# Attention block on one core: group statistics of the next image by a DRAM round trip in place of two averaging matmuls

**Profiler page.** The page is one execution under the profiler, slowest core; times in us unless marked ns, Lnnn a source line. Parts: engine busy times, 40 slices in busy tenths (PEclk is TensorE's granted clock), DMA queues, the critical chain, the costliest instruction groups (busy, mean ns, idle before and its releaser), DMA issues.

```text
span 2150.9 us, 23339 instructions
## 1 busy us (share of the span) xinstructions
PE 2127.5 (99%) x9400; PEld 1761.4 (82%) x9400; DVE 1387.8 (65%) x1966; ACT 793.9 (37%) x1165; POOL 304.5 (14%) x117
## 2 busy tenths in 40 slices
PE   6999999999999999999999999999999999999999
PEld 5888888888888888888888888888888888888887
DVE  8574675747658476674756757477573765847555
ACT  3351524415244261433514335152441614326141
POOL 4111110101102011120111101111020111201110
PEclk8999999999999999999999999999999999999999
DMA  3101020010200102001010100102001020010101
GB/s 120 40 11 69 1 79 1 20 59 1 79 1 30 50 1 79 1 35 44 10 69 0 61 19 15 64 1 79 1 20 59 1 79 1 30 50 1 40 0 40
DMA packets 30491, 72.94 MB, mean 34 GB/s; under 512 B 3504, under 2 KB 3760, under 8 KB 30384
## 3 DMA queue, kind: packets, MB, share of 16 engines
q1 hardware_dynamic: 30384, 71.46, 9.1%
HBM read 37.89 MB, written 33.55 MB: 33 GB/s over the span
## 4 chain that ended last, share of the span: by engine, by line
PE 98%; DVE 1%; issue 0%; DMA 0%; SPq 0%; ACT 0%; DVEq 0%
PE ring L167 33%; PE ring L168 32%; PE ring L169 32%; DVE p_lo L465 0%; DVE stats L487 0%; DMA xs<-wq 0%; DVE xs L551 0%; DVE run_max L474 0%; PE small L201 0%; DVE g_lo L480 0%; PE small L197 0%; DVE h_lo L520 0%; SPq L136 0%; ACT p_hi L305 0%; DVE h_bias L515 0%
## 5 line engine op out<-in xcount | busy, mean ns | idle before, releaser
L167 PE MATMUL ring<-h_hi,tv_hi 128*128 128x512 f32 x1024 | 399.8, 390 | 0.0
L169 PE MATMUL ring<-h_hi,tv_lo 128*128 128x512 f32 x1024 | 398.6, 389 | 0.0
L168 PE MATMUL ring<-h_lo,tv_hi 128*128 128x512 f32 x1024 | 398.5, 389 | 0.0
L167 PE MATMUL ring<-p_hi,tv_hi 128*128 128x512 f32 x1024 | 398.3, 389 | 0.0
L168 PE MATMUL ring<-p_lo,tv_hi 128*128 128x512 f32 x1024 | 398.3, 389 | 0.0
L169 PE MATMUL ring<-p_hi,tv_lo 128*128 128x512 f32 x1024 | 398.3, 389 | 0.0
L365 ACT ACTIVATE tv_hi<-ring,t_bias 128x512 fp32r<-128x512 f32 x128 | 88.3, 690 | 667.5 <-PE ring L169 667.5
L344 ACT ACTIVATE stage<-ring,keybias 128x512 f32<-128x512 f32 x256 | 173.4, 684 | 282.8 <-PE ring L169 282.8
L349 ACT ACTIVATE stage<-stage 128x512 f32<-128x512 f32 x256 | 161.5, 631 | 200.8 <-DVE stage L613 200.8
L592 DVE SCALAR_TENSOR_TENSOR tv_lo<-ring,t_bias,tv_hi 128x512 fp32r<-128x512 f32 x128 | 95.8, 750 | 202.8 <-ACT tv_hi L365 202.8
L608 DVE TENSOR_TENSOR run_max<-run_max,stage 128x512 f32<-128x512 f32 x192 | 132.4, 690 | 144.9 <-ACT stage L344 143.2
(11 more groups left out here) (96 smaller groups left out, 2964.5 us busy)
## 6 DMA issues: line engine op xcount, KB each, us to landing
xs<-x_in SPq DMA_DIRECT2D x64, 512.0 KB, 5.8
out<-xs SPq DMA_DIRECT2D x128, 256.0 KB, 2.0
xs<-wk SPq DMA_DIRECT2D x4, 256.0 KB, 3.9
xs<-wq SPq DMA_DIRECT2D x4, 256.0 KB, 4.8
stage<-wv SPq DMA_DIRECT2D x4, 256.0 KB, 8.2
stage<-wo_t SPq DMA_DIRECT2D x4, 256.0 KB, 8.5
avg<-block_avg SPq DMA_DIRECT2D x1, 64.0 KB, 8.1
eye<-ident SPq DMA_DIRECT2D x1, 64.0 KB, 8.7
```

The lines of the kernel that those rows point to most:

```text
L167: nc.tensor.matmul(ps_out, st_hi, m_hi, start=first, stop=False)
L168: nc.tensor.matmul(ps_out, st_hi, m_lo, start=False, stop=False)
L169: return nc.tensor.matmul(ps_out, st_lo, m_hi, start=False, stop=last)
```

**Timings so far.**

- median of three runs: 2152.97 us (2152.78 to 2154.66)
- the profiled execution: its time, its span: 2152.89 us, 2150.9 us
- TensorE (PE) busy, matmuls: 2127.5 us (99%), 9400
- VectorE (DVE) busy: 1387.8 us (65%)
- ScalarE (ACT) / GpSimd (POOL) busy: 793.9 us (37%) / 304.5 us (14%)
- granted TensorE clock, mean: 0.997
- chain that ended last: PE 98%, DVE 1%
- DMA: 72.94 MB, mean 34 GB/s

**Computes.**

```python
# x: (16, 512, 32, 32) f32; 32 groups of 16 channels; N = 1024 positions
h = group_norm(x, gn_w, gn_b)                    # mean and variance of a group of 16 channels, eps 1e-5
qkv = einsum('oc,bcn->bon', qkv_w, h) + qkv_b
q, k, v = split(qkv, 3, axis=1)
attn = softmax(einsum('bnc,bcm->bnm', q.T, k) / sqrt(512), axis=-1)
o = einsum('bnm,bmc->bnc', attn, v.T).T
return x + (einsum('oc,bcn->bon', out_w, o) + out_b)
```

**Modification.** From image 1 on, TensorE no longer takes part in the group statistics (image 0 is as before). VectorE's per-channel statistics (128 partitions x 4 x 12 values) are stored to DRAM and loaded back with one group per partition (32 x 192 values). VectorE aggregates each group in one instruction, GpSimd raises the variance to -0.5 as before, on 32x1 values, VectorE spreads mean and factor over the 16 channels of the group, and a second store and load bring them back to one channel per partition. All four transfers are on SyncE's queue, ahead of the output stores of the image.

```diff
+            def group_stats(n):
+                sp.wait_ge(s_stats, (n + 1) * CT * NB)
+                sp.dma_start(stats_d.rearrange("(k p) e -> p k e", p=P),
+                             stats[:, :, :, :].rearrange("p k s e -> p k (s e)")).then_inc(s_stats_out, DMA)
+                sp.wait_ge(s_stats_out, n * DMA)
+                sp.dma_start(of_group[:, :], stats_d.rearrange("(g q) e -> g (q e)", g=GROUPS)).then_inc(s_stats_in, DMA)
+                sp.wait_ge(s_gstep, n * GSTEP)
+                sp.dma_start(pair_d.rearrange("(g q) e -> g q e", g=GROUPS), group_pair[:, :, :]).then_inc(s_pair_out, DMA)
+                sp.wait_ge(s_pair_out, n * DMA)
+                sp.dma_start(pair[:, :, :], pair_d.rearrange("(k p) e -> p k e", p=P)).then_inc(s_pair_in, DMA)
+
             for b in range(B):
                 par = b % 2
+                if b + 1 < B:
+                    group_stats(b + 1)
...
@@ score_units
-                    if nb == 1 and b + 1 < B and m == 4:
-                        group_mean(b + 1)
@@ v_units
-                    if b + 1 < B and m == 3:
-                        group_var(b + 1)
@@ scalar
-                    act.wait_ge(s_norm, (b + 1) * NORM + NORM)
+                    act.wait_ge(s_affine, (b + 1) * 3)
@@ gpsimd
-                    inverse_deviation(b + 1)
+                    pool.wait_ge(s_gstep, b * GSTEP + 2)
+                    nc.gpsimd.tensor_tensor(group_rstd[:, :], group_veps[:, :], minus_half[0:GROUPS, 0:1],
+                                            ALU.pow).then_inc(s_grstd, 1)
@@ vector
+            def group_variance(n):
+                at = (n - 1) * GSTEP
+                dve.wait_ge(s_stats_in, n * DMA)
+                nc.vector.bn_aggr(group_mv[:, :], of_group[:, :]).then_inc(s_gstep, 1)
+                dve.wait_ge(s_gstep, at + 1)
+                nc.vector.tensor_scalar(group_veps[:, :], group_mv[:, 1:2], EPS, None, ALU.add).then_inc(s_gstep, 1)
+
+            def group_spread(n):
+
+                channels = [GROUPS, C // GROUPS]
+                dve.wait_ge(s_grstd, n)
+                nc.vector.tensor_copy(group_pair[:, :, 0], group_mv[:, 0:1].to_broadcast(channels)).then_inc(s_gstep, 1)
+                nc.vector.tensor_copy(group_pair[:, :, 1], group_rstd[:, 0:1].to_broadcast(channels)).then_inc(s_gstep, 1)
+
+            def affine_pair(n):
+                at = (n - 1) * 3
+                dve.wait_ge(s_pair_in, n * DMA)
+                nc.vector.tensor_tensor(h_scale[:, :], pair[:, :, 1], col[:, GW:GW + CT], ALU.mult).then_inc(s_affine, 1)
...
@@ vector, scores of image b
                     stats_part(b + 1, 7)
-                    stats_close(b + 1)
                 for m in range(MT):
                     subtract_max(b, 0, m)
...
                     if more and m == 5:
-                        about_mean(b + 1)
+                        group_variance(b + 1)
...
                     if more and m == 2:
-                        variance(b + 1)
-                    if more and m == 6:
-                        affine(b + 1)
+                        group_spread(b + 1)
+                    if more and m == 7:
+                        affine_pair(b + 1)
```

More of the change, by code:

```diff
@@ L62, in attention_kernel @@
         mv = sb("mv", [P, CT, 2])
+        of_group = sb("of_group", [GROUPS, C // GROUPS * NB * 6])
+        group_mv, group_veps, group_rstd = (sb(n, [GROUPS, k]) for n, k in
+                                            (("group_mv", 2), ("group_veps", 1), ("group_rstd", 1)))
+        group_pair = sb("group_pair", [GROUPS, C // GROUPS, 2])
+        pair = sb("pair", [P, CT, 2])
+        stats_d = nc.dram_tensor("stats_d", (C, NB * 6), FP32).ap()
+        pair_d = nc.dram_tensor("pair_d", (C, 2), FP32).ap()
         gmean, dmean, spread, veps, rstd, h_scale, shift, h_bias, minus_half = (
@@ L108, in attention_kernel @@
         s_stats, s_aggr = sem("stats_done"), sem("channel_stats_done")
+        s_stats_out, s_stats_in = sem("stats_in_dram"), sem("stats_by_group")
+        s_affine = sem("affine_step")
+        s_gstep, s_grstd = sem("group_step"), sem("group_rstd_done")
+        s_pair_out, s_pair_in = sem("pairs_in_dram"), sem("pairs_spread")
         s_mean, s_var = sem("group_mean_done"), sem("group_var_done")
@@ L123, in attention_kernel @@
         s_carrier = sem("wait_carrier")
-        NORM = 8
+        NORM, GSTEP = 8, 4
         def lone_wait(eng, which, count):
@@ L655, in add_input @@
                                                ALU.add).then_inc(s_result, 1)
+            def group_variance(n):
[13 more added lines that the diff above has]
+                nc.vector.tensor_tensor(h_scale[:, :], pair[:, :, 1], col[:, GW:GW + CT], ALU.mult).then_inc(s_affine, 1)
+                dve.wait_ge(s_affine, at + 1)
+                nc.vector.tensor_tensor(shift[:, :], h_scale[:, :], pair[:, :, 0], ALU.mult).then_inc(s_affine, 1)
+                dve.wait_ge(s_affine, at + 2)
+                nc.vector.tensor_tensor(h_bias[:, :], col[:, GB:GB + CT], shift[:, :], ALU.subtract).then_inc(s_affine, 1)
             for b in range(B):
```

**Outcome.** About level: a run takes 0.42% less time than it did.

The changed kernel took 2143.92 us (six runs, 2142.77 to 2147.64) beside 2153.59 us of the kernel before (six runs, 2151.29 to 2154.74): ratio 0.9958, 95% interval 0.9948 to 0.9969, 9.7 us less. In a second comparison, among the experiments, it was 2145.08 beside 2152.85 us, ratio 0.9961 (0.9949 to 0.9974), 7.8 us less. Forecast were 2145.6 us, in a range of 2144.0 to 2148.5.

A forecast was written before the change was run, and what follows sets the result against it. TensorE was taken to set the end, with 98% of the chain of waits. Removing two small products in each of 15 images, 30 x 0.25 = 7.5 us, with added work hidden, gave 2145.6 us, range 2144.0 to 2148.5.

The forecast's parts named there:

- Each product costs 0.25 us: On TensorE, one small averaging product shifts the big matmuls behind it by 0.25 us; 30 removed give 7.5 us.
- The round trips fit: First store and load have 11.9 us before first use, the second about 11 us on VectorE; the pairs fit.
- An estimate of 3 to 5 us for each transfer: Each new DRAM transfer lands in 3 to 5 us; the nearest small one, 128 rows of 96 bytes, took 3.2.
- The prediction's way to a slower kernel: Store and load of 512 short rows take 25.6 us; VectorE waits 13.7, 10.5 us unhidden per image: 2303 us.
- normalised input made later would still be in time: Normalised input, later by several microseconds, still meets its unit on TensorE, which starts a good 30 us on.
- VectorE's waits, if any, would be hidden by the seven banks: After the round trips VectorE should not wait, or wait where the seven banks hide it from TensorE.
- its sentence on the slower side: About 3 us of VectorE's wait are hidden: last v remainder ready at 1974.1, needed by TensorE at about 1977.3.

**Why the prediction was right.**

**The main cause.** TensorE has no gap in an image, and the change takes two small fp32 products out of each of 15 images: the distance from one image's start to the next fell from 131.07 to 130.56 us, and 15 x 0.506 = 7.6 us. With the two products put back into the changed kernel, their results unused, the distance was 131.07 again and the time 2152.6 us, beside 2153.0 of the kernel before. With products and round trips both left out it was 130.56, as in the changed kernel: the transfers cost TensorE nothing.

**Each product costs 0.25 us.** This was read from the shift of the matmuls behind one product, and it held: 0.506 / 2. The step did not ask why 4 columns cost more than the 0.227 us of a large matmul. A product in plain fp32 is two weight loads of 0.188 us and two short matmuls. That a 4-column matmul is too short to hide the load behind it would explain the price, but is not shown. What the runs show is that most of it goes with the number of such pairs: with the same products in the rounded fp32 type, one load each, they cost 0.14 us apiece, and the kernel took 2150.3 us beside 2153.0. The Trainium skill (FP8 and Floating Point Precision, section TensorE Precision Notes) puts true fp32 at four passes through the array; the trace shows two load and matmul pairs per product, and how many passes run inside a pair no run here shows.

**The round trips fit.** An estimate of 3 to 5 us for each transfer was too high: they landed after 2.5 and 1.7 us (24 KB of statistics out and back) and after 1.3 and 1.9 us (4 KB of pairs). The prediction's way to a slower kernel, 2303 us, was that a transfer of 512 short rows costs four times the 3.2 us that one of 128 rows took. The two with 512 rows, the store of the statistics and the load of the pairs, landed after 2.5 and 1.9 us, so it did not come about; the load of the statistics, which the prediction counted among them, has 32 rows of 768 bytes. The Trainium skill (DMA: Bandwidth & Descriptors, section Anatomy of one DMA — SWDGE (gpsimd) path) gives about 2 us that a DMA costs whatever its size, fitted on transfers issued from GpSimd; the four values here, of transfers issued from SyncE, lie on both sides of it. The prediction also held that normalised input made later would still be in time: VectorE's last affine step ended 91.7 us after the image's start in place of 90.7, and TensorE waits nowhere for that input.

**VectorE's waits, if any, would be hidden by the seven banks.** This step of the prediction was not needed, and it is wrong as it was put. VectorE waits for no transfer in the changed kernel, since its steps stand 11.9 and 10.6 us behind the data and the trips take 4.2 and 3.2. When it was made to wait at once for both trips, the kernel took 2233.6 us, 80.6 more than before the change. What limits it isn't the banks but the last v remainder (the last of eight low parts of v, which VectorE computes and the first output unit reads one by one). In the changed kernel TensorE wants it 3.2 us after VectorE has it ready; with both waits, in the image looked at, it came 7.2 us later, 4.0 us of that showed, and matmuls behind the gaps, at a granted clock of 0.57 in place of 1, cost 1.6 more. The prediction had the 3.2 us, as about 3 us, in its sentence on the slower side, and should have used it in the main one too. With the first wait alone the kernel took 2150.3 us beside 2145.1 of the changed kernel: 86 us of VectorE's waits cost 5, since the last v remainder then came 90.9 to 92.7 us after an image's start and TensorE wants it at 91.8. So the places of the new steps carry the result: the gain of 7.6 us needs them late.

**The predicted time.** 2145.6 us were forecast, 2144.0 to 2148.5; 2143.9 and, in a second comparison, 2145.1 were measured. The first lies 0.1 us under the lower bound; that the second lies so near the forecast is in part luck. The term that was missing is the stage ahead of image 0, which the change doesn't touch: the same changed kernel started image 0 at 45.2 us in one profile and at 48.9 in another, and spans of the kernel before spread over 6 us. A range of 4.5 us around a shift of 7.5 left too little for that.

**To carry to other kernels.**

Where one engine runs without gaps, the price of a small instruction on it is how far it shifts its followers, and work moved to other engines and to DRAM was free here as long as its results, and the work that it delays, came before that engine's next need of them. Put the consumer of a round trip late in an in-order queue: the same four transfers gave 7.6 us with their consumers 10 us behind and lost 81 us with the consumers directly behind. For a gain of half a per cent, compare the distance between repeated stages in two traces; it was exact to 0.01 us where times of whole runs spread over 6.

**What the runs showed of the hardware.**

In this kernel GpSimd does not pass from an all-reduce to an elementwise instruction at once. Its timeline in the changed kernel:

```profile
1945.49 3.31 POOL L457 PARTITION_ALL_REDUCE all_sum<-run_sum  x1
1955.50 0.59 POOL L469 TENSOR_TENSOR group_rstd<-group_veps,minus_half 32x1 f32<-32x1 f32 x1 [6.69 <-issue]
1981.88 3.25 POOL L457 PARTITION_ALL_REDUCE all_sum<-run_sum  x1 [25.80 <-issue]
```

The factor's operand was ready at 1935.4, and the all-reduce over at 1948.8 (such spans are rough), yet it starts 6.7 us later, with nothing in the profile that it waits for; the all-reduce after it starts 6.1 us after the sums at 1975.8. In all 15 images the step starts 6.7 to 7.5 us behind the all-reduce. In the kernel before, where the operand comes only 8.6 us behind the all-reduce, at 1966.00, the step starts 0.1 us after it:

```profile
1954.07 3.31 POOL L436 PARTITION_ALL_REDUCE all_sum<-run_sum  x1
1966.10 1.43 POOL L415 TENSOR_TENSOR rstd<-veps,minus_half 128x4 f32<-128x4 f32 x1 [8.72 <-DVE veps L507]
```

On this side the pause counts from the end of the all-reduce and not from the operand. On the way back it counts from the sums: the all-reduce behind the step starts 6.0 to 6.5 us after them in 15 images, and 0.2 us after them in the last image, which has no such step. Two all-reduces in a row, the maxima and the sums, show no pause either. It is the pause in front of the elementwise step, and not a transfer, that VectorE met in the changed kernel (3.0 us in 8 images). What GpSimd does in it, no run here tells.
